# Weighing the gathered rows of a group of 15 edge tiles by one VectorE operation in place of three

**Trace summary.** The page is one execution under the profiler, slowest core; times in us unless marked ns, Lnnn a source line. Parts: engine busy times, 40 slices in busy tenths (PEclk is TensorE's granted clock), DMA queues, the critical chain, the costliest instruction groups (busy, mean ns, idle before and its releaser), DMA issues.

```text
span 2096.5 us, 27157 instructions
## 1 busy us (share of the span) xinstructions
PE 1743.1 (83%) x8553; PEld 1452.7 (69%) x8553; DVE 1032.6 (49%) x2649; ACT 478.4 (23%) x927; POOL 1533.6 (73%) x1634
## 2 busy tenths in 40 slices
PE   3799989989989989899487888888787888787886
PEld 2687877878777777777366666666666766576765
DVE  7832222222222222222357676676676676666675
ACT  1122222222222222222112222222222222312222
POOL 6777777777777777777577777777777777777771
PEclk8999999999999999999679888899898889888898
DMA  5566555665565655664445555555554555545551
GB/s 156 146 188 162 164 166 159 169 165 166 163 166 158 164 163 161 164 164 137 110 125 136 144 139 133 139 144 136 144 136 132 144 143 136 145 133 136 144 141 40
DMA packets 299650, 307.04 MB, mean 146 GB/s; under 512 B 190374, under 2 KB 247630, under 8 KB 299503
## 3 DMA queue, kind: packets, MB, share of 16 engines
q0 software_dynamic: 77424, 214.93, 37.4%
q1 hardware_dynamic: 220364, 88.49, 16.2%
q10 hardware_dynamic: 1714, 1.84, 0.4%
HBM read 277.60 MB, written 27.45 MB: 146 GB/s over the span
## 4 chain that ended last, share of the span: by engine, by line
PE 27%; DVE 14%; POOL 4%; issue 4%; ACT 2%; DMA 0%; DVEq 0%; POOLq 0%
PE bank L1489 22%; POOL arena L1388 4%; DVE arena L1545 3%; PE bank L1454 1%; DVE bank L1650 1%; DVE arena L1656 1%; DVE arena L1654 1%; ACT L1505 1%; PE bank L1446 1%; DVE arena L1678 1%; DVE arena L1676 1%; DVE bank L1673 1%; DVE arena L1534 1%; ACT bank L1513 1%; DVE arena L1557 1%
## 5 line engine op out<-in xcount | busy, mean ns | idle before, releaser
L1388 POOL DMA_INDIRECT arena<-xp_dram,srcT x831 | 787.1, 947 | 270.5 <-issue 234.7
L335 POOL DMA_INDIRECT arena<-in_x,arena x782 | 743.1, 950 | 249.1 <-issue 221.2
L1489 PE MATMUL bank<-arena 128*128 128x264 f32 x2622 | 722.2, 428 | 18.8 <-DVE arena L1545 18.8
L571 PE MATMUL bank<-arena 128*128 128x257 f32 x2524 | 634.6, 387 | 23.1 <-DMA arena<-in_x,arena 22.9
L1489 PEld LDWEIGHTS bank<-arena 128*128 128x128 f32 x2622 | 534.7, 213 | 117.2 <-DVE arena L1545 24.2
L571 PEld LDWEIGHTS bank<-arena 128*128 128x128 f32 x2524 | 460.5, 192 | 85.3 <-DMA arena<-in_x,arena 22.7
L736 DVE TENSOR_TENSOR arena<-bank,arena 128x312 f32<-128x312 f32 x196 | 94.6, 483 | 575.1 <-PE bank L571 575.0
L1545 DVE TENSOR_TENSOR arena<-arena,bank 128x1280 f32<-128x1280 f32 (+1 forms) x167 | 244.7, 1465 | 0.0
L1534 DVE TENSOR_TENSOR arena<-bank,relS 128x375 f32<-128x375 f32 x167 | 90.4, 542 | 82.0 <-PE bank L1489 82.0
L514 PE MATMUL bank<-ident,arena 128*128 128x128 f32 x294 | 61.6, 291 | 71.9 <-ACT arena L639 37.4
L506 PEld LDWEIGHTS bank<-v_edge,arena 128*128 128x128 f32 x832 | 109.3, 192 | 5.5
(11 more groups left out here) (177 smaller groups left out, 1532.7 us busy)
## 6 DMA issues: line engine op xcount, KB each, us to landing
arena<-in_edge_attr SPq DMA_DIRECT2D x51, 512.0 KB
arena<-adst_dram SPq DMA_DIRECT2D x887, 1.0 KB
arena<-xp_dram,srcT POOLq DMA_INDIRECT x831, 2.8
arena<-in_x,arena POOLq DMA_INDIRECT x782, 2.9
arena<-seg_dram SPq DMA_DIRECT2D x56, 192.0 KB
xp_dram<-arena SPq DMA_DIRECT2D x49, 132.0 KB
x_bias_dram<-arena SPq DMA_DIRECT2D x49, 128.0 KB
x_beta_dram<-arena SPq DMA_DIRECT2D x49, 128.0 KB
```

What stands on the lines that cost most here:

```text
L335: nc.gpsimd.indirect_dma_start(out=ring[:, r, t % BATCH, 0:D], out_offset=None, in_=x[:, :], in_offset=bass.IndirectOffsetOnAxis(ap=src0[: ...
L571: last = nc.tensor.matmul(SUM[c % 2][:, 0:D + 1], strips[:, t % STRIPS, at:at + P], ring[:, r, t % BATCH, 0:D + 1], start=(t == OPENS0[c]) ...
L1388: nc.gpsimd.indirect_dma_start(out=rows[:, held(t), :], out_offset=None, in_=xp_dram[:, :], in_offset=bass.IndirectOffsetOnAxis(ap=srcT[:, ...
L1489: last = nc.tensor.matmul(SUM[c % 2][:, 0:XROW], strips1[:, t % SPAN_TILES, at:at + P], rows[:, held(t), :], start=(t == OPENS[c]), stop=( ...
```

**Timings so far.**

| what | value |
|---|---|
| time, median of 3 runs | 2102.78 us (2098.43 to 2103.84) |
| the profiled execution: its own time | 2098.18 us |
| the profiled execution: its span | 2096.5 us |
| busy: TensorE matmuls, VectorE, ScalarE, GpSimd | 1743.1, 1032.6, 478.4, 1533.6 us |
| L1545, weigh: count, busy | 167, 244.7 us |
| L1489, sums of tiles on TensorE: records, busy | 2622, 722.2 us |
| L1388, gathers: count, busy | 831, 787.1 us |

**Reference program.**

```python
alpha = leaky_relu(a_src[src] + a_dst[dst] + a_edge, 0.2)      # (edges, heads)
m     = segment_max(alpha, dst)
ea    = exp(alpha - m[dst])
den   = segment_sum(ea, dst)
out   = segment_sum(xp[src] * (ea / (den[dst] + 1e-16))[:, :, None], dst)
y     = layernorm(x + out + bias) * gamma + beta
x     = layernorm(x + y)
```

**Modification.** The list of pieces has one entry per group instead of three (two for the first group), and the operations of the later pieces, which stood 4 tiles ahead of their tiles, are gone. TensorE waits for one weighing per group. The operation itself is the same, over 15 tiles (3,840 columns) instead of 5 (1,280 columns).

```diff
-            size = STEP if COUNT[q] == SPAN_TILES else -(-COUNT[q] // 2)
-            pieces += [(q, a, min(size, end - a)) for a in range(first, end, size)]
+            pieces.append((q, first, COUNT[q]))
...
-        WEIGH_AHEAD, BEFORE = 4, 15
+        BEFORE = 15
...
                     if q is not None:
                         keep_weights(q)
                         weigh(*pieces[piece_at[START[q]]])
-                    n = piece_at.get(t + WEIGH_AHEAD)
-                    if n is not None and pieces[n][1] != START[pieces[n][0]]:
-                        weigh(*pieces[n])
```

**Effect.** New time over old: 1.0118, so slower.

| what | before | after |
|---|---|---|
| time, median | 2102.51 us (2098.43 to 2103.84) | 2125.68 us (2123.73 to 2130.58) |
| ratio, 95% interval | | 1.0118 (1.0104 to 1.0132) |
| span of the profiled execution | 2096.5 us | 2122.1 us |
| TensorE matmuls busy | 1743.1 us | 1765.7 us |
| VectorE busy | 1032.6 us | 1025.0 us |

The kernel became 23 us slower. In the kernel after, the lines of the gathers, sums, strips, window comparison and weighing have numbers one lower, those of the block ends four lower.

A forecast was written before the change was run, and what follows sets the result against it. The prediction took GpSimd's gathers to set the attention stage's pace. From 2102.8 us it took off 1.5 us for the last weighing and about 1 us for a quicker softmax, giving about 2100.3 us, range 2094 to 2110 us.

The forecast's parts named there:

- the sizes on VectorE and in the tail: One weighing takes 4.1 us, saving VectorE 0.3 us a group; the tail shrinks by 1.5 us and about 1 us.
- TensorE's loop gets as fast or a little faster: In the attention stage, TensorE was to keep up with the gathers, which would still end at 2053.3 us.
- about 0.1 us a group: TensorE's delay at a group's first tile, with the weighing ending at 1714.5 against about 1714.4 us; 6 us if nothing absorbs it.
- the waits on the weighing gone: In the attention stage, TensorE's 18.8 us in 13 waits on weighing pieces were to go away.
- one group, at 1710 us: The group used to estimate exposure: its weighing starts at 1710.39 us and would end at 1714.5 us.
- only the tail can change: Gathers still end at 2053.3 us, so savings come only after them: 1.5 us from the last weighing, about 1 from softmax.
- Gathers that never wait: In the attention stage, GpSimd's 60 waits on TensorE, 18.3 us in all, were read as no gather being really held up.
- The counterforecast: Block ends queue behind the 4.1 us weighing, TensorE loses 0.4 us in 56 groups: about 2122 us; slower by over 0.3%: 0.16.

**Why the prediction was wrong.**

**The main cause.** The change puts 4.1 us of VectorE work in one stretch where three stretches of 1.48 us stood five tiles apart. VectorE takes its program in order, so all that stands behind the weighing waits for the end of all 15 tiles: the first sum of the group, the next group's window comparison, and by way of a block end ScalarE's copy for the look-up of node values. TensorE needs one of them next, whichever it is. A cycle of 17 groups, after which the pattern of blocks and groups repeats, took 318 to 320 us before, the pace of the gathers (319.3 us), and 327 to 331 us after; at the end of the stage the last logits (the first VectorE step that needs a group's gathers) were 28.0 us late, the rest of the kernel gave 2.4 us back, and 25.6 us of span is what is left. That place and length, and not the fusing, do it is shown by the kernel with three separate weighings, each waited for by itself, all at the place of the first: 1.0188 times the time before, slower than the change itself (1.0118). In a late cycle of that kernel TensorE had the busy time and the clock of before, and the cycle was still 9.6 us longer. That the loss goes by several ways at once is shown by closing them: with the softmax chain and the weighing five tiles earlier, or with the window comparison moved ahead of the weighing, a cycle took 327.6 to 327.7 us, as with the change (1.0082 and 1.0093, the latter not clear of the change's 1.0118); with both it took 324.2 us and the kernel 1.0045.

**Right: the sizes on VectorE and in the tail.** The prediction estimated 4.1 us for 3,840 columns and 0.3 us saved per group; it measured 4.144 us and 0.28 us (3 x 1.476 less 4.144). It gave the gathers' end as unmoved at 2053.3 us (measured 2054.8) and a tail about 2.5 us shorter (measured 2.4 from the last logits on). The waits elsewhere in the softmax chain did shrink, by 44 us over the three that fell.

**The step that failed: "TensorE's loop gets as fast or a little faster", with an exposure of "about 0.1 us a group" and the waits on the weighing gone.** The prediction took the 18.8 us that TensorE waited for weighings before (13 waits) as the price of having pieces, and counted them as a gain. But 12 of the 13 are waits at a group's first tile, for the first piece, and that one the change makes 2.67 us later; only the last, in the tail, is on a later piece. In one such group the wait was 0.83 us before and 3.50 us after. Measured in the stage: 66.5 us in 28 waits in place of 18.8 us in 13.

The 0.1 us came from one group, at 1710 us, in which VectorE took up the softmax weights as soon as TensorE had turned them back (transposed them) and TensorE had about 4.4 us of sums in the five tiles before. In 5 of each 17 groups VectorE comes to the weights from a block's layer norm, 1.4 to 2.5 us late, before the change as after it; and in the group of 3.50 us TensorE's sums up to the wait took only 2.84 us. The trace of the kernel before had this in every cycle, so a reading over 17 groups would have shown it.

**The second half of that step: that only the tail can change.** Gathers that never wait were taken as proof that the loop keeps up, and as the limit of any loss. They only show that the loop is within the ring of 60 tiles. Before, it did keep up: after 1100 us VectorE still had to wait for gathers five times, 5.3 us in all. After, it never did; the gathers still waited for TensorE no longer than 0.3 us at a time, and the last logits started 31.4 us after the last gather, not 4.9 us. With three weighings in one place it fell further behind, and gathers waited up to 5.0 us.

**The counterforecast was near, in part by luck.** The prediction's own case for the other side named block ends queued behind the 4.1 us, 0.4 us lost in each of 56 groups, TensorE falling behind the gathers, and 2122 us; measured were 2125.68 us. The falling behind was right. But in the changed kernel the wait that rose is the one on the weighing itself, and it falls on 28 of the 56 groups, up to 4.6 us at a time, not evenly. The way by block ends became the longest only when the other two were closed. Slower was given 0.16, with the one group at 1710 us as the measure.

**What stays open.** The share of the clock. In a cycle of the changed kernel TensorE is idle as long as before (59.9 and 59.5 us), and the added 7 us are busy time at a granted clock of 0.86 in place of 0.88. A lower clock isn't needed for such a loss: with three weighings in one place, and with the chain and the weighing five tiles earlier, a cycle was as long or longer with TensorE's busy time as before, and the added time was idle time. Nor does the clock give the time back: with TensorE kept busy in the four longest waits of a cycle it was at 0.87 to 0.90, and the kernel took 1.015. But with the chain earlier and the window comparison ahead, what is left of the loss (3.9 us in the cycle read) is all busy time, at 0.85, and there a wait of 6.61 us was followed by products at a granted clock of 0.50. How the change's own 7 us divide into late VectorE work and a slower clock after long waits was not separated: no run moved the clock and nothing else.

**What to carry to other kernels.**

Before merging operations of an engine that works in order, ask what stands right behind them in its program and how soon another engine needs it; here 0.28 us saved on VectorE in each group came with 25.6 us of span, some 0.46 us a group. Where work of different block lengths interleaves (15 and 17 tiles here), read a whole period of the pattern, not one group; and for each wait that a change should remove, look which operation it is on, and whether that one gets earlier or later. A producer that never waits doesn't show that its consumers keep up when a deep ring lies between them: compare the times at which consumer and producer end.

**What the runs showed of the hardware.**

A VectorE multiply of fp32 with a broadcast operand from PSUM costs a fixed part and a part per column: (4144 - 1476) / 2560 = 1.04 ns a column, which leaves 0.14 us per operation. The Trainium skill, "VectorE: DVE Perf Modes", section "The TRN2 errata — SBUF-src ops pay a fixed extra latency per instruction", says that a large tile pays the fixed part once and many small ones each time. This trace agrees, with 0.28 us for two operations less. The same page of the Trainium skill, section "Rules for kernel authors", advises a low count of operations in chains. VectorE's busy time did fall here, from 1032.6 to 1025.0 us, but two operations fewer in each group went with 1.18% more time of the kernel.

The window comparison depends on nothing that the weighing makes, and it still started only as the weighing ended (1810.60 us after an operation from 1806.27 on for 4.14 us). The Trainium skill, "PSUM — Partial Sum Buffer", section "Engine vs sequencer instructions", calls the queues of VectorE and ScalarE strictly first in, first out; the trace agrees. ScalarE shows the same in the run with chain and window comparison earlier: a copy whose input TensorE had finished by 1600.8 us started at 1608.54 us, behind an operation that waited for VectorE.
